# Another order for the pair loop of a latent attention, with the maxima turned by transposes

**Profile.** One profiled execution on the slowest core, in us unless ns is written; L12 is line 12 of the kernel. 1 busy time (PEld: TensorE's weight loads), 2 busy tenths in 40 slices (PEclk: granted clock), 3 DMA queues, 4 the chain that ended last, 5 costly groups with the idle time before them and its releaser, 6 DMA issues. The chain is left out here.

```text
span 174.2 us, 3062 instructions; the slowest of 8 cores (170.9 to 174.2 us)
## 1 busy us (share of the span) xinstructions
PE 158.4 (91%) x1159; PEld 124.0 (71%) x1161; DVE 106.4 (61%) x209; ACT 80.0 (46%) x146; POOL 82.6 (47%) x97
## 2 busy tenths in 40 slices
PE   6779899999999969999898789889979999988993
PEld 2237688889897747789696289769857566565993
DVE  0032847757691894897988785587786774015741
ACT  3012514333252331272459589736766548344620
POOL 4011493959980599469987691057991000001000
PEclk9999999999999996999999999999999999999999
DMA  6899999999999149999100000000000000000001
GB/s 96 250 319 338 318 347 319 329 317 355 322 314 292 54 120 384 249 231 292 58 0 0 0 0 4 0 0 0 0 4 0 2 4 0 0 0 0 4 0 60
DMA packets 6897, 23.42 MB, mean 134 GB/s; under 512 B 995, under 2 KB 2147, under 8 KB 6244
## 3 DMA queue, kind: packets, MB, share of 16 engines
q1 hardware_dynamic: 6884, 23.24, 43.3%
HBM read 22.98 MB, written 0.26 MB: 133 GB/s over the span
## 5 line engine op out<-in xcount | busy, mean ns | idle before, releaser
L384 POOL TENSOR_TENSOR rowc<-rowc,bvw 128x256 f32<-128x256 f32 x32 | 24.5, 765 | 2.5
L458 PE MATMUL ps<-ring,ctxT 128*64 128x256 f32 x128 | 18.2, 430 | 2.3 <-DMA ring<-in_wgroups 2.3
L350 POOL TENSOR_TENSOR rstd<-vareps,mhalf 128x2 f32<-128x2 f32 x4 | 2.8, 702 | 36.9 <-DVE vareps L1226 25.2
L458 PEld LDWEIGHTS ps<-kT,ring 128*128 128x128 f32 x128 | 14.9, 192 | 1.7 <-issue 1.7
L458 PE MATMUL ps<-kT,ring 128*128 128x65 f32 x128 | 15.3, 273 | 0.9 <-DVE WK_lo L1024 0.7
L458 PEld LDWEIGHTS ps<-ring,ctxT 128*64 128x64 f32 x128 | 9.3, 152 | 9.2 <-issue 3.9
L378 POOL TENSOR_TENSOR bvw<-ring,consts 128x1024 f32<-128x1024 f32 x8 | 15.6, 1949 | 0.4
L358 POOL TENSOR_TENSOR w_lo<-ring,w_hi 128x2048 fp32r<-128x2048 f32 x3 | 14.2, 4740 | 0.8 <-ACT w_hi L905 0.6
L874 ACT ACTIVATE kv_raw<-ps 128x512 f32<-128x512 f32 x8 | 4.8, 595 | 20.1 <-PE ps L458 20.1
L1198 DVE TENSOR_REDUCE mx<-ps 128x2 f32<-128x640 f32 x16 | 12.7, 820 | 0.9 <-PE ps L458 0.6
L980 ACT ACTIVATE plat<-ps 128x512 f32<-128x512 f32 x16 | 8.7, 595 | 7.8 <-PE ps L458 7.7
(11 more groups left out here) (166 smaller groups left out, 433.0 us busy)
## 6 DMA issues: line engine op xcount, KB each, us to landing
ring<-in_wgroups SPq DMA_DIRECT2D x32, 512.0 KB, 14.7
ring<-in_wmlp SPq DMA_DIRECT2D x4, 1024.0 KB, 7.7
l1w<-in_l1w SPq DMA_DIRECT2D x1, 1024.0 KB, 11.0
rows_bc<-in_rows SPq DMA_DIRECT2D x4, 128.0 KB, 10.7
x_sb<-in_x SPq DMA_DIRECT2D x1, 256.0 KB, 8.0
out<-out_sb SPq DMA_DIRECT2D x2, 128.0 KB, 1.8
consts<-in_consts SPq DMA_DIRECT2D x1, 99.0 KB, 6.1
ctxT<-in_ctxT SPq DMA_DIRECT2D x1, 64.0 KB, 2.0
```

What stands on the lines that cost most here:

```text
L350: nc.gpsimd.tensor_tensor(rstd[:], vareps[:], mhalf[:].unsqueeze(1).broadcast_to([P, QT, 1]), ALU.pow).then_inc(sem("rstd_done"), 1)
L384: nc.gpsimd.tensor_tensor(rowc[:, g // NG], rowc[:, g // NG], bvw[:, h], ALU.add).then_inc(sem("rowc_done"), 1)
L458: return pe.matmul(o, w, r, start=start, stop=stop, **k)
```

**Old kernel.**

- time, median of 3 runs: 176.39 us (176.0 to 176.62)
- span of the profiled execution, slowest core: 174.2 us
- spans of the 8 cores: 170.9 to 174.2 us
- TensorE matmuls busy: 158.4 us, 91%
- TensorE weight loads busy: 124.0 us, 71%
- VectorE busy: 106.4 us, 61%
- ScalarE busy: 80.0 us, 46%
- GpSimd busy: 82.6 us, 47%

**Reference program.**

```python
# per batch element: x = context (64 rows), latents = output of L0 (256 rows), H = 256, 16 heads of 16
h = jnp.concatenate([x, latents], axis=1)
q = (latents @ q_w + q_b).reshape(b, k_len, NH, DH)
kv = (h @ kv_w + kv_b).reshape(b, p + k_len, NH, DH, 2)
kmat, v = (kv[..., 0], kv[..., 1])
attn = jnp.einsum('bkhd,bnhd->bhkn', q, kmat) / DH
attn = jnp.where(full_mask[:, None, None, :], attn, -jnp.inf)
attn = jax.nn.softmax(attn.astype(jnp.float32), axis=-1)
attn_out = jnp.einsum('bhkn,bnhd->bkhd', attn, v).reshape(b, k_len, H)
```

**Patch.** The loop over pairs gets another order: each iteration turns the maxima of the pair before, computes the odd logits at once, then a second pass, blocks of values and the next even logits, in some iterations a second pass behind them. The tables say which. The maxima lie in one row of slots of 32 columns behind 96 columns of zeros, so that a window of 128 columns ends with the wanted slot; `turn_max` transposes this window instead of multiplying a slot of 32 columns by the identity. The rows above 96 that the transpose also writes are not read.

```diff
-LAG = 3
-
-VALUES_BETWEEN = {5: (0, 0), 6: (0, 2), 7: (1, 0)}
-VALUES_AFTER = {5: (0, 1), 7: (1, 1)}
+SECOND_BEFORE = {3: 1, 4: 2, 5: 3}
+SECOND_AFTER = {2: 0, 5: 4, 6: 5, 7: 6}
+VALUES = {4: (0, (0,)), 5: (0, (1, 2)), 6: (1, (0, 1)), 7: (1, (2,))}
...
-        mx1 = sb("mx1", [P, QT, PAIRS_1, P - ROWS])
+        mx1 = sb("mx1", [P, ROWS + QT * PAIRS_1 * (P - ROWS)])
...
+        max_slots = mx1[:, ROWS:].rearrange("p (n r) -> p n r", r=P - ROWS)
...
-            nc.gpsimd.memset(mx1[:, :, :, 0:1], -1.0).then_inc(sem("mx_zero"), 1)
+            nc.gpsimd.memset(max_slots[:, :, 0:1], -1.0).then_inc(sem("mx_zero"), 1)
...
-                    ins = mm(ps[SINGLE, TURN_MAX[qt], N1:N1 + P], mx1[:, qt, i, :], ident[:])
+                    n = QT * i + qt
+                    ins = pe.transpose(ps[:, TURN_MAX[qt], N1:N1 + P], mx1[:, n * (P - ROWS):n * (P - ROWS) + P], ident[:])
...
             stack_k(1, 0); stack_k(1, 1)
+            first(4)
 
             for i in range(2, PAIRS_1):
-                first(2 * i)
-                if i > LAG:
-                    second(i - LAG)
-                if i in VALUES_BETWEEN:
-                    group, part = VALUES_BETWEEN[i]
-                    values(group, (part,))
                 turn_max(i - 1); first(2 * i + 1)
-                if i == LAG:
-                    second(0)
-                if i in VALUES_AFTER:
-                    group, part = VALUES_AFTER[i]
-                    values(group, (part,))
-            second(PAIRS_1 - 3)
+                if i in SECOND_BEFORE:
+                    second(SECOND_BEFORE[i])
+                if i in VALUES:
+                    values(*VALUES[i])
+                if i < PAIRS_1 - 1:
+                    first(2 * i + 2)
+                if i in SECOND_AFTER:
+                    second(SECOND_AFTER[i])
             turn_max(PAIRS_1 - 1)
-            values(1, (2,))
-            second(PAIRS_1 - 2)
             values(2, (0,))
-            turn_values(0)
             second(PAIRS_1 - 1)
             values(2, (1, 2))
+            turn_values(0)
...
-                V.tensor_reduce(mx1[:, qt, i, 1:3], ps[:, MAXB + 2 * (n % 2):MAXB + 2 * (n % 2) + 2, 0:N1], AX.X, ALU.max
+                V.tensor_reduce(max_slots[:, n, 1:3], ps[:, MAXB + 2 * (n % 2):MAXB + 2 * (n % 2) + 2, 0:N1], AX.X, ALU.max
```

**Predicted.** TensorE's stream and a TensorE-VectorE loop were taken to bound the latent attention; laid out again, the last turn came about 0.7 us earlier and the part behind some 0.8 us shorter: -1.5 us, 174.9 us, range 173.7 to 176.0.

**After the run.** Faster: a run takes 1.8% less time than it did.

| | before | after |
|---|---|---|
| time, median | 176.39 us (176.0 to 176.62) | 173.09 us (172.96 to 173.43) |
| ratio to before | | 0.9818, 95% interval 0.9803 to 0.9834 |
| span of the profiled execution | 174.2 us | 170.9 us |
| TensorE matmuls | 158.4 us, 1159 | 155.3 us, 1145 |
| TensorE weight loads | 124.0 us, 1161 | 122.6 us, 1145 |

What follows compares the result with a forecast made beforehand.

Steps and rivals of the forecast that it cites:

- the price of a turn: Latent attention: two transposes should load in about 0.2 us against 0.36 us, saving about 1.3 us of TensorE over eight turns.
- the loop's floor: TensorE-VectorE loop in the latent attention: least time between turns, about 2.35 us, letting some of the 1.3 us be lost.
- the waits without a named releaser: Latent attention: TensorE gaps of 3.0 us with no named releaser, beside 3.0 us in six waits for the reduction.
- the loop between TensorE and VectorE: Latent attention: turn, negated copy, next reduction, half of the 1.55 us pair: 2.50 us, where the turn really came after 2.96.
- The order: Loop over pairs: odd logits go straight behind the turn, all other work behind them, where it fills the wait.
- two iterations full of work: Loop over pairs: two iterations with second passes and two blocks of values take about 3.5 and 2.8 us.
- four light ones: Loop over pairs: the forecast had three iterations running at the floor of 2.4 us.
- The last turn of the maxima: End of the loop over pairs: the last turn comes about 0.7 us earlier.
- The part behind the loop: Behind the loop: one second pass instead of three is left, waiting for the last maxima; some 0.8 us shorter.
- The way to slower: Second passes of pairs 4 to 6 delay even logits and reductions by 0.5 us in most iterations: about 177.3 us.
- everything behind moves along with it: Behind the latent attention: everything is a chain on TensorE and moves along, -1.5 us.

**Why the prediction was right in its direction and wrong in its size.**

The forecast was 174.9 us, 1.5 us less than before; the kernel took 173.09 us, 3.3 us less. A turn is the pair of TensorE instructions that brings a pair's maxima onto rows. The table has the time from turn to turn, in us, by the first load of each turn; the column behind them goes from the last turn of the maxima to the first turned attention, and the stage is the sum. A narrow turn is the one of the kernel before, two matmuls with stationary operands of 32 columns; "wide matmul" is the same over the window of 128 columns.

| turn, order | 0-1 | 1-2 | 2-3 | 3-4 | 4-5 | 5-6 | 6-7 | 7-attention | stage | ratio |
|---|---|---|---|---|---|---|---|---|---|---|
| narrow, old (before) | 2.72 | 2.59 | 3.12 | 2.59 | 2.96 | 2.78 | 2.59 | 5.80 | 25.15 | 1 |
| narrow, new | 2.75 | 2.85 | 2.59 | 2.70 | 3.72 | 3.12 | 2.59 | 4.94 | 25.26 | 1.0018 |
| wide matmul, old | 2.50 | 2.48 | 2.80 | 2.49 | 3.16 | 2.49 | 2.48 | 6.03 | 24.43 | 0.9935 |
| wide matmul, new | 2.50 | 2.79 | 2.49 | 2.49 | 3.41 | 2.83 | 2.49 | 5.02 | 24.02 | 0.9913 |
| transposes, old | 2.26 | 2.46 | 2.55 | 2.25 | 2.88 | 2.22 | 2.21 | 5.74 | 22.57 | 0.9844 |
| transposes, new (after) | 2.25 | 2.82 | 2.25 | 2.22 | 3.15 | 2.60 | 2.25 | 4.76 | 22.30 | 0.9818 |

**The main cause** of the 3.3 us is the turn of the maxima, made by two transposes on the full width of TensorE instead of two matmuls with stationary operands of 32 columns. With it alone, in the old order, the kernel took 173.84 us (ratio 0.9844, 0.9814 to 0.9875) and the stage 2.58 us less. With the new order alone it took 176.54 us (1.0018, 0.9986 to 1.005); that kernel has the new layout of the maxima as well, so the layout by itself brings nothing that can be measured either. Timed with the wide matmul in the old order, the kernel took 175.35 us (0.9935, 0.9909 to 0.996). So of the 2.58 us, the full width brings 0.72 and the halved number of loads and matmuls 1.86; in the new order it is 1.24 and 1.72 us.

**The step that failed** is the price of a turn. The forecast said that a turn needs 0.2 us instead of 0.36 us of loads, 1.3 us for eight turns, and that the loop's floor would eat some of it. It counted the loads alone. From the turn to the odd logits it was 0.56 us before and is 0.17 to 0.21 us after, because the narrow turn also had a gap of 0.20 us behind it, and one of 0.19 us ahead of it where full-width work stood there and TensorE didn't wait anyway. The forecast had seen these gaps among the waits without a named releaser, 3.0 us in all, and gave them no cause. Out of a steady stream the turn takes 0.88 us before, 0.57 us as a matmul on the full width (123.99 to 124.56 us in its trace) and 0.34 us as transposes. The first step is what the two gaps cost, less what four wider loads cost more; the second is what the halved number of loads and matmuls gives.

The Trainium skill, page "TensorEngine Tiling (Array Packing)", section "Key Properties", says that changing the tiling mode drains TensorE, whereas changing the tile doesn't. On the change of mode this trace agrees: there are gaps of 0.19 and 0.20 us around the narrow turn and none around the wide one. The same page, "Gotcha 2: Feature Incompatibilities", excludes transpose mode for FP32 with column tiling, which no run here tried.

**The floor moved further than forecast.** The forecast put the loop between TensorE and VectorE at 2.50 us, lowered it to about 2.35 us by the loads that a turn saves, and let it swallow part of the gain. The turn and the odd logits behind it are a part of that loop, as VectorE's copy of the maxima waits for both. So the loop loses what the turn loses, gap included: its shortest steps fell from 2.59 to 2.48 us with the wide matmul, where turn to odd logits went from 0.56 to 0.45 us, and to 2.21 us with the transposes, where it went to 0.17 us. The gap ahead of a turn doesn't show in these steps.

**The order was read wrongly.** The forecast said that the new order puts the odd logits straight behind the turn. They stood there already. What it does is to bring one second pass and one block of values from behind the last turn of the maxima to ahead of it. With transposes, the move of the two makes the seven steps of the loop 0.71 us longer (17.54 against 16.83) and the part behind them 0.98 us shorter (4.76 against 5.74): 0.27 us are left, which the times don't resolve (ratio 0.9818, 0.9803 to 0.9834, against 0.9844, 0.9814 to 0.9875). With narrow turns it is 0.97 us longer and 0.86 us shorter, a loss of 0.11 us. A likely reason for the difference is in the order of work: in the old order four of the eight narrow turns have values, narrow as well, next to them and share their switches; in the new one only one does. The wide matmuls are in keeping with it. They take away four narrow stretches in the old order and seven in the new one, and bring 0.72 and 1.24 us, 0.18 us each; with them the order brings 0.41 us (24.43 less 24.02). That is a reading of the traces, and no run varied the switches alone.

The forecast's figures for the order were rough, too: two iterations full of work took 3.15 and 2.60 us instead of 3.5 and 2.8, and four light ones 2.22 to 2.25 us instead of 2.4. The one with the second pass of pair 0 took 2.82 us, and the forecast had no term for it. The last turn of the maxima came 1.81 us earlier, counted from the first (19.35 to 17.54), not 0.7: the transposes by themselves bring it 2.52 us forward (to 16.83), and the order takes 0.71 us of that back. The part behind the loop became 1.04 us shorter, close to the forecast 0.8, and nearly all of that by the order.

**The way to slower** was a real one, in the wrong place. The forecast feared that the second passes of pairs 4 to 6, waiting for their maxima, would hold up the even logits and with them the reductions. In the kernel after, only those of pairs 6 and 7 wait for their maxima, 0.54 and 0.44 us, and no even logits stand behind them; the turn behind pair 6's then still waits 0.20 us for the reduction. The second pass of pair 0 waits 0.72 us, for ScalarE's copies of the stacked keys, behind the even logits and ahead of a turn. Where such a pass stands ahead of the even logits as well, it costs much: with the old order and the second pass two pairs behind instead of three the kernel took 178.03 us (1.012, 1.0071 to 1.017), and two turns that had been 2.59 us apart were 4.35 us apart.

**Right** were the direction, that TensorE's stream and its loop with VectorE both set the time of this stage, that everything behind moves along with it, and that two transposes load in about 0.2 us.

**What to carry to other kernels.**

Price an instruction on TensorE by what it takes out of the stream, from the load before it to the load behind it, and not by its own loads: in a steady stream, the turn with its operands of 32 columns between full-width ones cost as much in gaps (about 0.4 us) as in loads (0.36 us). Padding it to the full width took the gaps away; letting narrow operations stand together should save some of them, too, which no run tried by itself. A transpose halves the loads of an FP32 matmul by the identity, and over eight turns that was worth more (1.86 and 1.72 us of the stage) than the padding (0.72 and 1.24 us). And a piece that sits inside a loop between two engines lowers that loop's floor when it shrinks, so its gain isn't swallowed. Moving work from behind this loop into it mostly changed where the time was spent.

**What the hardware did that was not expected.**

Going from operands of 128 columns to stationary operands of 32 took 0.17 to 0.20 us. Coming back took 0.20 us behind a narrow turn, but 0.41 us behind narrow blocks of values, whose moving operands have 256 columns and not 128; whether that is the reason wasn't tried. The profile put some of these gaps down to another engine's work that the instruction didn't need or that had long ended. A matmul by the identity over 128 columns and one over 32 columns are not far apart in themselves: 0.45 and 0.36 us for four loads. A transpose of 128 columns leaves one load and one matmul in the trace where the FP32 matmul leaves two of each, and it steps at 0.10 us a load against 0.11 us.
